# Decoder layer on one core: query, key and cross-attention work reordered, parts written once to DRAM

## The edit

Five things move. Each part of queries and keys is written once to `q_way` and `k_way` in the order 1, 0, 2, and the six slots are read back as three overlapping pairs; keys are stacked by batch, batch 0 from ScalarE's queue, the others from the sync engine's. The cross-value projection leaves the start and stands as `("xv", 0)` before the first unit; the copy of the key pattern is GpSimd's alone; the table is cut before the third and fourth cut. In the last units, cross queries, scores and masks of tile 0 stand a unit earlier, and behind them cross values and the output projection go ahead of the relative values of tile 1; two of three filler matmuls go. Gated products have four buffers, and the hidden layer waits for banks one pair at a time. The last product of tile 1 has its row blocks k outermost and uses four banks. Lines of "..." leave out renamed semaphores, bank numbers and the like.

```diff
-Q_PART = (0, 1, 0, 1, 0, 2)
-K_PART = (1, 1, 2, 0, 0, 0)
+Q_PART = (1, 0, 1, 0, 0, 2)
+K_PART = (1, 0, 0, 2, 1, 0)
+
+
+IMAGE = (1, 0, 2)
+Q_FIRST, K_FIRST = (0, 0, 1), (0, 1, 0)
...
+def pair_rows(ip, s):
+    rows = list(range(P))[wide_rows(ip)] + list(range(P))[narrow_rows(ip)]
+    first, last = rows[16 * s], rows[16 * s + 15]
+    return slice(first, last + 1, (last - first) // 15)
...
-PAIRS = ([("rel", n) for n in range(2 * REL_GROUPS)] + [("unit", q) for q in range(UNITS)] + [("rv", 3), ("rv", 2)])
+PAIRS = ([("rel", n) for n in range(2 * REL_GROUPS)] + [("xv", 0)] + [("unit", q) for q in range(UNITS)] +
+         [("rv", 3), ("rv", 2)])
...
+        gated_at = [[silu[:, 0], silu[:, 1]] + [sc[:, 2 * n:2 * n + 2].rearrange("p t j -> p (t j)") for n in range(2)],
+                    [sc[:, 2 * n:2 * n + 2].rearrange("p t j -> p (t j)") for n in range(NO)]]
...
-        q_way = nc.dram_tensor("q_way", [2, 2, SLOTS, D, 256], BF16, kind="Internal").ap()
-        k_way = nc.dram_tensor("k_way", [2, SLOTS, D, 512], BF16, kind="Internal").ap()
+        q_way = nc.dram_tensor("q_way", [2, 2, 3, D, 256], BF16, kind="Internal").ap()
+        k_way = nc.dram_tensor("k_way", [B, 3, D, S], BF16, kind="Internal").ap()
...
+        def stack_keys(engine, b):
+            engine.wait_ge(k_out[b], 16)
+            engine.wait_ge(pattern_set, b // 2 + 1)
+            for ip in range(2):
+                for s in range(SLOTS // 2):
+                    engine.dma_start(k_st[pair_rows(ip, s), b].rearrange("r h j -> r (h j)"),
+                                     k_way[b, K_FIRST[s]:K_FIRST[s] + 2].rearrange("m (d h) t -> (m d) (h t)", h=H)
+                                     ).then_inc(k_stacked[b], 16)
...
-            def write_parts(c):
-                what, n = CUTS[c]
-                sp.wait_ge(parts_done, c + 1)
-                for part in range(3):
-                    slots = [s for s in range(SLOTS) if (Q_PART, K_PART)[what == "k"][s] == part]
-                    step = slots[1] - slots[0] if len(slots) > 1 else 1
-                    to = slice(slots[0], slots[-1] + 1, step)
-                    if what == "q":
-                        for ip in range(2):
-                            sp.dma_start(q_way[n, ip, to].rearrange("s c t -> c s t"),
-                                         q_part[:, n, part:part + 1, ip * 256:(ip + 1) * 256].to_broadcast(
-                                             [P, len(slots), 256])).then_inc(parts_out[c], 16)
-                    else:
-                        sp.dma_start(k_way[n, to].rearrange("s c t -> c s t"),
-                                     k_part[:, n, part:part + 1, :].to_broadcast([P, len(slots), 512])
-                                     ).then_inc(parts_out[c], 16)
-
-            def stack_parts(c):
-                what, n = CUTS[c]
-                sp.wait_ge(parts_out[c], 16 * N_WAYS * (2 if what == "q" else 1))
-                if what == "q":
-                    sp.wait_ge(zeros_set, n + 1)
-                else:
-                    sp.wait_ge((pattern_pool, pattern_act)[n], 1)
+            def write_queries(f):
+                sp.wait_ge(parts_done, 2 * f + 1)
                 for ip in range(2):
-                    for r, slots in ((wide_rows(ip), slice(0, WIDE_SLOTS)), (narrow_rows(ip), slice(WIDE_SLOTS, SLOTS))):
-                        if what == "q":
-                            sp.dma_start(q_st[r, n, ip].rearrange("r h k b -> r (h k b)"),
-                                         q_way[n, ip, slots].rearrange("s (d h) t -> (s d) (h t)", h=H)
-                                         ).then_inc(stacked[c], 16)
-                        else:
-                            sp.dma_start(k_st[r, n].rearrange("r h b j -> r (h b j)"),
-                                         k_way[n, slots].rearrange("s (d h) t -> (s d) (h t)", h=H)
-                                         ).then_inc(stacked[c], 16)
-
-            write_parts(0)
-            write_parts(1)
-            stack_parts(0)
-            stack_parts(1)
-            write_parts(2)
-            write_parts(3)
-            stack_parts(3)
-            stack_parts(2)
+                    sp.dma_start(q_way[f, ip].rearrange("m c t -> c m t"),
+                                 q_part[:, f, :, ip * 256:(ip + 1) * 256]).then_inc(q_out[f], 16)
+
+            def write_keys(half):
+                sp.wait_ge(parts_done, 2 * half + 2)
+                for e in range(2):
+                    sp.dma_start(k_way[2 * half + e].rearrange("m c t -> c m t"),
+                                 k_part[:, half, :, e * S:(e + 1) * S]).then_inc(k_out[2 * half + e], 16)
+
+            def stack_queries(f):
+                sp.wait_ge(q_out[f], 16 * 2)
+                sp.wait_ge(zeros_set, f + 1)
+                for ip in range(2):
+                    for s in range(SLOTS // 2):
+                        sp.dma_start(q_st[pair_rows(ip, s), f, ip].rearrange("r h k b -> r (h k b)"),
+                                     q_way[f, ip, Q_FIRST[s]:Q_FIRST[s] + 2].rearrange("m (d h) t -> (m d) (h t)", h=H)
+                                     ).then_inc(q_stacked[f], 16)
+
+            write_queries(0)
+            write_keys(0)
+            stack_queries(0)
+            stack_keys(sp, 1)
+            write_queries(1)
+            write_keys(1)
+            stack_keys(sp, 2)
+            stack_queries(1)
+            stack_keys(sp, 3)
...
-            for n in range(2):
-                pe.wait_ge(kT_copied, n + 1)
-                for e in range(4):
-                    t = 4 * n + e
-                    last = mm(ps[:, 6 + n, e * D:(e + 1) * D], ctx_sb[:, t * P:(t + 1) * P], xw_sb[:, WV, :],
-                              start=True, stop=True)
+            def cross_projection():
+                pair_free("xv", 0)
+                bank = bank_of("xv", 0)
+                for t in range(NT):
+                    last = mm(ps[:, bank + t // 4, t % 4 * D:(t % 4 + 1) * D], ctx_sb[:, t * P:(t + 1) * P],
+                              xw_sb[:, WV, :], start=True, stop=True)
                 last.then_inc(xv_ready, 1)
...
-                if layer == 0 and o == 0:
-                    pe.wait_ge(gate_read, NO * (f + 1))
+                if layer == 0 and o % 2 == 0:
+                    pe.wait_ge(gate_read, NO * f + 3 + o // 2)
...
-                for b in range(B):
+                    for b in range(B):
+                        for k in range(NO):
+                            if b == 0:
+                                pe.wait_ge(mid2_done, k + 1)
+                            last = mm(ps[:, BANKS[0][b // 2], b % 2 * D:(b % 2 + 1) * D],
+                                      hid3[:, f, k, b * P:(b + 1) * P], w3_sb[:, k, :],
+                                      start=(k == 0), stop=(k == NO - 1))
+                        if b % 2:
+                            last.then_inc(ffn_ready, 1)
+                else:
+                    pe.wait_ge(ln_var, 2 * NORMS.index((2, 0)) + 2)
                     for k in range(NO):
-                        if b == 0:
-                            pe.wait_ge(mid2_done, NO * f + k + 1)
-                        last = mm(ps[:, BANKS[f][b // 2], b % 2 * D:(b % 2 + 1) * D],
-                                  hid3[:, f, k, b * P:(b + 1) * P], w3_sb[:, k, :],
-                                  start=(k == 0), stop=(k == NO - 1))
-                    if b % 2:
-                        last.then_inc(ffn_ready, 1)
-
-            pe.wait_ge(parts_done, len(CUTS))
+                        pe.wait_ge(mid2_done, NO + k + 1)
+                        for b in range(B):
+                            last = mm(ps[:, BANKS[0][b], 0:D], hid3[:, f, k, b * P:(b + 1) * P], w3_sb[:, k, :],
+                                      start=(k == 0), stop=(k == NO - 1))
+                            if b % 2 and k == NO - 1:
+                                last.then_inc(ffn_ready, 1)
+
             pe.wait_ge(table_done, 1)
-            pe.wait_ge(far_masked, 1)
-            pe.wait_ge(xv_copied, 2)
+            pe.wait_ge(kT_copied, 2)
             pe.wait_ge(v_copied, 2)
-            pe.wait_ge(stacked[Q_CUT[0]], 16 * N_STACK)
+            pe.wait_ge(q_stacked[0], 16 * N_STACK)
             for n in range(REL_FIRST):
                 relative(n)
-            pe.wait_ge(stacked[K_CUT[0]], 16 * N_STACK)
+            pe.wait_ge(far_masked, 1)
+            pe.wait_ge(parts_done, len(CUTS))
             for u in range(AHEAD):
                 if u % G == 0 and u >= G:
                     turn_shift(u // G - 1)
                 natural(u)
                 if REL_FIRST + u < 2 * REL_GROUPS:
                     relative(REL_FIRST + u)
+            cross_projection()
...
-                if q == 28:
-                    cross_q(0)
                 if q >= 1:
                     values(q - 1)
                 if q in PE_RV:
                     relative_values(0, PE_RV.index(q))
-                if q == 29:
```

(141 more changed lines are left out.)

23 lines of the change are left out of this document (9 added, 14 removed).

## What the kernel has to compute

```python
# B, S, D = 4, 256, 128; H = 16 heads of 8; clip at 32; hidden width 512
scores = einsum('bihd,bjhd->bhij', Q, K) * c + einsum('bihd,ijd->bhij', Q, rel_k) * c
attn = softmax(scores)
ctx = einsum('bhij,bjhd->bihd', attn, V) + einsum('bhij,ijd->bihd', attn, rel_v)
x = layernorm(x + ctx @ Wo.T + b_o)
x = layernorm(x + cross_attention(x, ctx_1024, mask))          # one head of 128
h = silu(x @ w1.T * s1) * (x @ w2.T * s2)
h = gelu(gelu(h @ h1.T * g1) @ h2.T * g2)
x = layernorm(x + h @ w3.T * s3)
```

## Where the time went without the edit

| what | value |
|---|---|
| two timed executions | 269.3 and 377.5 us (median 323.4) |
| the profiled execution's own time, and its span | 268.96 us, 267.2 us |
| mean granted TensorE clock | 0.932 |
| busy, share of the span | PE 84%, DVE 62%, ACT 49%, POOL 25% |
| chain that ended last, by engine | PE 48%, DVE 29%, ACT 9%, DMA 4% |
| HBM read, written | 12.34 MB, 3.87 MB |
| DMA share and PE clock, 10 to 20 us | 0.87, 0.95 |
| DMA share and PE clock, 20 to 30 us | 0.95, 0.67 |
| PE busy, 170 to 190 us | 12.6 of 20 us |
| TensorE's wait for the shift rows (L489 on q_st<-m_way) | 1.9 us |
| ScalarE's copy of the key pattern (L761) | 3.61 us |
| one DMA issue on the sync engine's queue (L329) | 0.59 to 0.60 us |

### Its profile

The page is one execution under the profiler, slowest core; times in us unless marked ns, Lnnn a source line. Parts: engine busy times, 40 slices in busy tenths (PEclk is TensorE's granted clock), DMA queues, the critical chain, the costliest instruction groups (busy, mean ns, idle before and its releaser), DMA issues.

```text
span 267.2 us, 5262 instructions
## 1 busy us (share of the span) xinstructions
PE 223.4 (84%) x2166; PEld 170.3 (64%) x2166; DVE 165.4 (62%) x353; ACT 129.6 (49%) x199; POOL 66.6 (25%) x117
## 2 busy tenths in 40 slices
PE   2965888886999998997998889577599899499992
PEld 1554666664878776666776666256378788378782
DVE  6992588888899994438694641875634152512604
ACT  1574256563454537736467572235279424544320
POOL 6034022111351305301349110810610020000202
PEclk9997599999799998998699999989979999979998
DMA  5798898001000001012120141000000000000011
GB/s 165 217 274 266 251 289 282 4 0 32 2 2 2 2 2 25 7 62 98 50 112 0 7 155 64 15 0 4 0 0 0 0 4 0 0 0 2 0 39 39
DMA packets 11719, 16.54 MB, mean 62 GB/s; under 512 B 1432, under 2 KB 8856, under 8 KB 11288
## 3 DMA queue, kind: packets, MB, share of 16 engines
q1 hardware_dynamic: 11696, 16.22, 19.7%
HBM read 12.34 MB, written 3.87 MB: 61 GB/s over the span
## 4 chain that ended last, share of the span: by engine, by line
PE 48%; DVE 29%; ACT 9%; DMA 4%; issue 4%; SPq 2%; POOL 2%; POOLq 0%; DVEq 0%; ACTq 0%
PE ps L652 14%; DVE mq L1152 10%; PE ps L489 7%; PE ps L508 5%; PE ps L544 4%; PE ps L637 3%; PE ps L515 3%; DVE mr L1155 3%; DMA k_st<-k_way 3%; DVE q_st L1108 3%; PE ps L663 3%; PE ps L463 2%; DVE R L1175 2%; ACT sc L846 1%; PE ps L605 1%
## 5 line engine op out<-in xcount | busy, mean ns | idle before, releaser
L1152 DVE TENSOR_REDUCE mq<-ps 128x2 f32<-128x512 f32 x64 | 41.1, 684 | 11.2 <-PE ps L463 10.9
L652 PE MATMUL ps<-hid,h_upper 128*128 128x512 f32 x128 | 43.2, 420 | 4.9 <-DVE silu L1288 3.9
L489 PE MATMUL ps<-q_st,k_st 128*128 128x128 bf16 x256 | 34.8, 292 | 1.9 <-DMA q_st<-m_way 1.9
L652 PEld LDWEIGHTS ps<-hid,h_upper 128*128 128x128 f32 x128 | 24.8, 199 | 11.7 <-DVE silu L1288 4.5
L489 PEld LDWEIGHTS ps<-q_st,k_st 128*128 128x128 bf16 x256 | 25.6, 113 | 9.0 <-issue 5.4
L806 ACT ACTIVATE poth<-ps 128x512 f32<-128x512 f32 x32 | 19.0, 593 | 21.2 <-DVE ps L1172 21.2
L463 PE MATMUL ps<-k_st,q_st 128*64 128x256 bf16 x256 | 23.9, 305 | 3.8 <-DMA k_st<-k_way 3.4
L1026 POOL TENSOR_SCALAR rstd<-mv 128x2 f32<-128x2 f32 x12 | 3.6, 296 | 92.9 <-DVE mv L1243 92.7
L652 PE MATMUL ps<-hid,h_lower 128*128 128x512 f32 x64 | 26.2, 410 | 0.0
L1175 DVE TENSOR_TENSOR R<-ps,R 128x512 f32<-128x512 f32 x32 | 22.0, 688 | 2.9 <-PE ps L489 2.6
L791 ACT ACTIVATE R<-ps 128x1024 f32<-128x1024 f32 x16 | 16.3, 1023 | 14.9 <-PE ps L446 14.9
(11 more groups left out here) (140 smaller groups left out, 419.6 us busy)
## 6 DMA issues: line engine op xcount, KB each, us to landing
k_st<-k_way SPq DMA_DIRECT2D x4, 512.0 KB, 5.3
h_whole<-in_h SPq DMA_DIRECT2D x2, 1024.0 KB, 5.2
q_st<-q_way SPq DMA_DIRECT2D x4, 256.0 KB, 4.8
k_st<-k_way SPq DMA_DIRECT2D x4, 256.0 KB, 6.5
q_way<-q_part SPq DMA_DIRECT2D x4, 192.0 KB, 4.6
k_way<-k_part SPq DMA_DIRECT2D x2, 384.0 KB, 3.9
slide<-in_relv SPq DMA_DIRECT2D x1, 768.0 KB, 8.7
xT_sb<-in_xT SPq DMA_DIRECT2D x2, 256.0 KB, 3.3
```

Of the source, the lines that this page charges most:

```text
L489: last = mm(ps[:, at, k * P:(k + 1) * P], k_st[:, b // 2, h, b % 2, jh * P:(jh + 1) * P], queries(f, b, h), start=True, stop=True)
L652: last = mm(ps[:, BANKS[f][o], :], h_part[layer][m][:, c:c + P], hid[f][:, layer, a, k, :], start=(k == 0 and n == 0), stop=(k == NO - 1 a ...
L1152: v.tensor_reduce(mq[:, at, h:h + 2], ps[:, n % 2, :].rearrange("p (h j) -> p h j", h=2), AX.X, ALU.max).then_inc(nat_read, 1)
```

## Forecast, written ahead of the run

Bounds differ by stage: key transfer at the start, relative values at the hand-over, TensorE's waits for gated products in the gates. Sum: 269.3 - 4.5 + 0.5 - 4.5 - 2.5 = 258.3 us; predicted 258, range 251 to 265.

## Measured

Run time went down by 4.3%.

The changed kernel takes 257.1 us (median of 11, 255.4 to 258.9) against 269.7 us before (median of 10): a ratio of 0.957, 95% interval 0.953 to 0.961. The ratio compares fast executions only, so it leaves out the slow ones of the kernel before, the 377.5 us shown further up among them, and comes out a little nearer to 1 than the two medians do. The profiled execution took 257.88 us, its span is 256.1 us (267.2 before), HBM writes fell from 3.87 to 2.29 MB, and the mean granted TensorE clock went from 0.932 to 0.958.

A forecast was written before the change was run, and what follows sets the result against it.

The forecast's parts named there:

- 4.5 us at the start: Start: half the key bytes and less written traffic ahead take 4.5 us off, all on the path.
- 3.5 at the hand-over to the network: Hand-over: output projection goes first, so 3.58 us of relative values run under the normalization; with the last units 4.5 us off.
- 1 more in the last units of the loop: End of unit loop: scores and exponentials of tile 0, moved up a unit, empty it: another 1 us off.
- 2.5 in the gates: Gates, both tiles: four buffers and finer bank waits return about half of TensorE's waits, 2.5 us.
- way to slower: Twenty more stacking issues deliver tile 1's queries and later keys late, fewer fillers lower the gates' clock: 276 us; slower 0.02.
- halve the keys' last piece: Start: the stacked keys' last DMA piece of 7.44 us, with half the bytes, takes 3.7 us.
- Up to 1 us was feared: Before the first scores: cross-value projection lands where TensorE waited 1.9 us for shift rows, 0 to 1 us lost.
- two waits for gated products: Gates: TensorE waited 3.9 and 1.0 us for gated products; about half was to return.
- The last product gained nothing, as forecast: End: products start about 0.8 us earlier, but both halves finish together, so VectorE no longer overlaps the first half's moments: 0.

## Looking back

### Why the prediction was right, and where its terms were off

The kernel went from 269.7 to 257.1 us (ratio 0.957, 0.953 to 0.961); 258 us was forecast, from 251 to 265. The forecast added four gains: 4.5 us at the start, 3.5 at the hand-over to the network with 1 more in the last units of the loop, and 2.5 in the gates. The total was met in part by luck, because terms that were too large and terms that were too small cancelled.

**The main cause is the order at the hand-over.** The second piece of tile 1's relative values stood on TensorE between cross values and the cross output projection of tile 0, on whose result normalization, turn and gates wait. With that order alone put back the kernel took 263.3 us (ratio 0.978, 0.974 to 0.983), 6 us more, about half of the whole gain. The traces show the mechanism: 7.43 us from the last values to the output projection before, 3.73 us after, and 8.2 us from there to the first gate product in both. The prediction moved 3.58 us of relative values under the normalization and counted 3.5 us; the two traces have 3.69 us for this stretch. Mechanism right, and in the trace the size too; in the time it was too small. The traced executions of the two kernels, 262.68 and 257.88 us, lie 4.8 us apart and not 6. The moved work fits with nothing to spare: the chain of the changed kernel runs through it, through ScalarE's copy of its result (1.03 us) and through VectorE's transpose, to the gate.

**The two filler matmuls taken away were not tried by themselves, and the traces show no cost in the changed kernel.** The forecast's way to slower had them lower the clock in the gates. With one filler and the new order the 8.2 us are unchanged at a granted clock of 1.00, and tile 0's network runs at a mean clock of 0.90 to 0.97 in the six traces with one filler, at 0.94 and 0.90 in the two with three. Only with the old order, where TensorE waits up to 3.1 us at a time, did the 8.2 us become 8.55, at 0.83; those 0.35 us are in the 6 us above.

**The last units were forecast at 1 us and gave 1 to 2.** With masks and exponentials of tile 0 a unit earlier, the way from unit 16 to the end of the last values took 45.1 to 45.3 us in four traces at a mean clock of 0.96 and 46.2 us in one at 0.93; without, 47.1 to 48.2 us in three traces at 0.93. With this part alone put back the median was 258.4 us, 1.3 us more, with intervals that overlap. The part of the gap that the clock has (0.96 against 0.93) is not shown to come from the move.

**The start was sized 4.5 us; with the start alone the kernel gained 2.7 us (ratio 0.990, 0.981 to 0.999).** That is the kernel in which parts are written once and stacked by batch, and everything from the last units on is as before. The step that failed was to halve the keys' last piece, 7.44 us, with their bytes. With half the bytes, issued from ScalarE's queue, it still took 5.89 to 7.09 us in four traces with the new start, and TensorE waited 0.3 to 1.5 us for it; what helped more is that the piece began at 18.6 us and not at 20.48. In the fifth trace, the changed kernel's own, the keys were in time and the queries came last. The queries gained nothing: in the kernel before the first product on them, at 23.50 us, waited 1.0 us for ScalarE's copy of the cross values and not for them, and with that copy out of the way they still let it start only at 22.22 to 23.43 us. The keys' own transfers held them back, for with all keys on the sync engine's queue, behind the queries, that product started at 19.88 us. The first key product moved by 2.1 to 3.3 us, and the first scores by 1.8 to 3.85 us, against the one trace of the kernel before. Waiting for two batches of keys together instead of one put the first key product at 26.71 us, against 24.65 to 25.86, so the split by batch carries 0.9 to 2.1 us of it. What the fewer written bytes are worth was not tried by itself.

**Part of the start's gain is TensorE's clock, which the prediction left out.** Of TensorE's two levels, 1.2 and 2.4 GHz, a granted clock of 0.50 is the lower one throughout. After a wait of 6.6 us for the queries the changed kernel worked at 0.71 from 24 to 28 us and at 1.00 from 28 to 36 us; the kernel with the start alone, after 5.8 us, at 0.50 and 0.80; the kernel before, after waits of 1.0 and 3.4 us, at 0.71 from 28 to 36 us. The second has the same start as the changed kernel, and its first scores still came 1.94 us later, 0.38 of them already at the first key product. The Trainium skill, TensorE: Matmul & The Clock Gate, section "What's actually happening", says that the throttled state is the default and activity releases it; the rows agree: the low stretches follow the idle ones.

**Cross values ahead of the first unit cost nothing that shows.** Up to 1 us was feared. They took 1.98 us of TensorE's time from 60.79 us, and scores started at 62.77, at once; TensorE used to wait 1.9 us there for the shift rows. In the other kernels with the new start the chain runs through the transfer of the shift rows and not through the cross values.

**The gates were sized 2.5 us over both tiles; tile 1 gave 2.20 us and tile 0 none.** Four buffers and finer waits for banks were to return half of two waits for gated products. In tile 0 the hidden layer did start 0.76 us sooner after the first gate product (11.44 us against 12.20), but it then waited for tile 1's first normalization, 3.3 us in three waits, 2.7 the longest, where 3.8 us were waited before. The whole stretch became 0.83 us longer, at a mean granted clock of 0.90 against 0.94. Only in tile 1, with nothing else between the gates, did a wait of 2.7 us shrink to 1.1 + 0.4, 1.2 us less. The other 1.0 us is the clock: behind the wait of 2.7 us it fell in all three traces with two buffers (means of 0.90 to 0.95), and in the five with four buffers it stayed at 1.00. With buffers and bank waits put back the median was 258.6 us, 1.5 us more, with intervals that overlap. The step that failed was to treat the two waits alike without asking what each tile waits for next.

**The last product gained nothing, as forecast.** It ends 0.8 us sooner after the last hidden product (3.15 us against 3.95), as forecast too. VectorE's first sum after it starts 3.17 us after the last hidden product, and its second, on which the end hangs, 4.40 us after, where it was 3.98 us before: both halves end together, so VectorE does the first half's moments after the product and no longer under it. To the end of the kernel it is 0.43 us more.

**The strongest way to slower did exist, and was too small.** It was that the twenty more issues deliver tile 1's queries late. In the changed kernel they are in time. With batch 0's six issues moved to the sync queue ahead of them they came late by 0.7 us, and that kernel's earlier start, 1.0 to 2.2 us at the first key product, left no gain (257.7 us).

### What to carry to other kernels

Work that nothing waits for soon should stand on its engine behind the last step of the chain that does; it is free only as long as the chain's own next steps are not kept waiting by it or by what other engines do with its result. Here 3.6 us of TensorE and a copy of 1.03 us just fitted. Do not count half the time for half the bytes: here the last piece of the keys went from 7.44 us to between 5.9 and 7.1. When the transfer that binds is cut, look for the next one to land, and whether the new transfers run beside it. A wait removed ahead of another wait returns nothing, so price every buffer by what the engine waits for next, and by the clock that the wait costs behind it.

### What the hardware showed that was not expected

Issuing transfers from a second queue delayed the first one's: with 0.79 MB of keys issued from ScalarE between 15.2 and 18.9 us, products on the queries started at 22.22 to 23.43 us in five traces, and at 19.88 us without, though the last query issue stood at 17.3 and 17.06 us. The keys themselves were used no earlier for it: from 24.65 to 25.86 us, and from 23.69 us when they stood behind the queries on one queue. Traces of the same start differ by 2.1 us at the first scores, 62.77 to 64.86 us; the two late ones have a granted clock of 0.80 and 0.82 between 28 and 36 us, the three early ones 1.00. That is as much as several of the changes measured here. And one wait of 2.7 us on TensorE cost more behind it, in clock: 1.0 us in the kernel before and 2.3 us in the kernel with two buffers put back (35.16 us for tile 1's stretch against 31.64, of which 1.2 are the wait itself).
